# One sequence-mixing and expert layer on eight cores: the stack of split Q and K built by six strided DMAs in place of twelve, with another order of the steps

## The chip, the cores and the metric

The kernel runs on the 8 cores of one Trainium2 chip. The 32 sequences are shared out, four to a core; no core talks to another. The time is in device microseconds (us), that of the slowest core, and the profile shows the slowest core of one execution.

## The reference

x is 32 sequences of N = 256 tokens with D = 128 features, all in fp32. Cut to what is computed:

```python
def L0_attn(x):                       # gated slot attention, H = 8 heads of 16, M = 64 slots
    q, k, v = silu(x @ Wq), silu(x @ Wk), x @ Wv
    log_f = log_sigmoid(x @ Wf1 @ Wf2);  s = 1 - exp(log_f)
    ok = scan(hk -> hk * exp(g_t) + k_t s_t, read with q_t)
    ov = scan(hv -> hv * exp(g_t) + s_t v_t, read with softmax(ok))
    out = ov * sigmoid(x @ Wg1 @ Wg2)
    return rms_norm_by_head(out) * norm_w @ Wo
def L0_ffn(x):                        # causal attention, 16 heads of 8; then 8 experts, top 2
    x = x + causal_attention(layernorm(x))
    nx2 = layernorm(x)
    gates = softmax over the two largest of nx2 @ gate_W, 0 elsewhere
    return x + sum_e gates[e] * (gelu(nx2 @ fc1_w[e].T + fc1_b[e]) @ fc2_w[e].T + fc2_b[e])
x = layernorm(x + L0_attn(x))
x = layernorm(x + L0_ffn(x))
```

## The kernel before, in words

Each core does four sequences, and each sequence runs through three stages whose steps have names. **A0 to A3** are the gated slot attention of sequences 0 to 3, the two scans done in chunks: `proj`, `gf`, `kt`, `pt`, `gp` (projections and gates), `y`, `dv`, `yt`, `kty`, `ht` (states), `ok`, `softmax`, `qet`, `r`, `ov` (reads), `og`, `ot`, `pr`, `x1` (output, norm). **B0 to B3** are causal attention and gating: `x1c` and `nht` (norm and transpose), `pqk` (projections of Q, K and V), `sc0` to `sc11` (scores, only for each row's maximum), `mt`, `s0` to `s11` with `av0` to `av3` (transposed scores, exponential, product with V), `tr`, `at`, `pr2`, `nh2` (output and second norm), `lg`, `gate`, `gt`. **M0 to M3** are the experts, all eight on every token: 16 `up` units of four matmuls 128x256, `b2`, 16 `down` units, `end0` and `end1`. `W0.w` is a step of TensorE alone, one matmul whose result nobody reads.

The stages share two sets of buffers each. A0, A2 and A3 live in the tile `arena`, and A1 in the space that the expert weights `fc1s`, `hx`, `fc2s` fill later; B0, B1 and B2 use one attention lane (names ending in `_attn`), and B3 a second one that is cut out of `arena` once A3 is done. GpSimd (POOL) fills the second lane by memsets (`fill_attn`, L1389).

The order of everything is one table, the string SCHEDULE. `_order` splits it into steps, and `in_order` lets each engine go through the table and issue those steps for which it has a function:

```python
for part, step, i, unit in ORDER:
    if (part, step) in steps:
        steps[part, step](i, *unit)
```

So every engine issues its instructions in the table's order, and semaphores join the engines. An engine that waits for one step holds up all its later ones.

The part that the change rebuilds is the stack. Q and K are projected in fp32 and VectorE splits them in `pqk` (L1089 to L1105) into three bf16 parts, so that a sum of six products of parts, the pairs (p, r) with p + r < 3, gives a score at nearly fp32 accuracy. The head size is 8, so that six pairs make 48 contraction rows. TensorE wants the pairs of one head below each other in partitions: rows `8 * row` to `8 * row + 8` of `Qst` hold part p of pair `row` with (head, token) along the free axis, and `Kst` holds part r. Since the parts come with the features of Q and K on 128 partitions, SyncE (SP) moves them by DMAs between two tiles of SBUF, one for each pair and tensor:

```python
sp.dma_start(S.Qst[at], S.parts[:, part, 0, :]).then_inc(S.s_q_stack, 16)
```

That is 128 partitions of 512 bytes, written into eight neighbouring partitions. Twelve such DMAs make the stack of one B step, and `sc` on TensorE waits for all of them. Rows up to KMAX = 96 are multiplied; three more (96 to 98) later hold the row maxima, split likewise, which `mt` writes by a DMA. `sc` units are reduced by VectorE (`nmax_attn`, L1117), `s` units go through ScalarE's exponential (L1320).

On the other engines these lines come up below: `centre` (L909, VectorE, the last step of a norm), the state steps of A (L930 to L995, VectorE; L1442 and L1450, POOL), the gates of the experts (L1174 to L1180), the accumulation of the expert outputs (`acc`, L1206), and ScalarE's copies (L1282) and gelu (L1362). L511 is the helper that issues nearly every matmul on TensorE.

## Time and profile before

| What | us |
|---|---|
| median of 3 runs (lowest, highest) | 387.13 (386.25, 388.44) |
| the profiled execution's own time | 384.57 |
| its span, slowest core | 382.8 |
| spans of the 8 cores | 378.8 to 382.8 |
| TensorE busy (share of the span) | 323.5 (85%) |
| VectorE busy | 206.7 (54%) |
| ScalarE busy | 161.5 (42%) |
| GpSimd busy | 86.0 (22%) |

The span runs from the first to the last instruction on the slowest core, the profiled execution's own time also holds what lies around it, and the median is over other executions. Busy time counts an engine's work, and not its waits. In the chain of work that ended last TensorE has 63%, VectorE 22%, ScalarE 8%, and the DMAs 1%. The DMAs moved 11.18 MB in 11099 packets; 48 of the DMAs (64.0 KB each) are those of the stack.

In the rows further down PE is TensorE's matmul, PEld its weight load, DVE VectorE, ACT ScalarE, POOL GpSimd and SP SyncE; PEclk is the clock granted to TensorE, 1.00 being full speed, and "x4" counts instructions. A timeline row gives the start, the time to the end of the group, the engine, the line, the operation with the tiles it writes and reads, and in brackets the idle time ahead of it and what ended it.

### The profile page before, as it was taken

To read this page: it belongs to the slowest core of one execution; us is meant where nothing else is said; L and a number is where in the kernel's file an instruction comes from. 1 tells how busy PE (TensorE), PEld (TensorE's weight loads), DVE (VectorE), ACT (ScalarE), POOL (GpSimd) and SP (SyncE) were. 2 spreads that over 40 slices of the span, in tenths; PEclk is the share of its full clock that TensorE was granted. 3 is DMA by queue.
4 is the path that set the end of the run, shared out by engine and by line. 5 is a ranking of instruction groups with operands and counts; after the bars stand their busy time and mean duration, and the time that the engine had idled before them with its cause. 6 is when DMAs were issued, how large, how long until landed. Compare 5 with 4: busy or idle time off the path is not lost.

```text
span 382.8 us, 6913 instructions; the slowest of 8 cores (378.8 to 382.8 us)
## 1 busy us (share of the span) xinstructions
PE 323.5 (85%) x2812; PEld 252.0 (66%) x2812; DVE 206.7 (54%) x565; ACT 161.5 (42%) x288; POOL 86.0 (22%) x128
## 2 busy tenths in 40 slices
...
DMA packets 11099, 11.18 MB, mean 29 GB/s; under 512 B 892, under 2 KB 10300, under 8 KB 10812
## 3 DMA queue, kind: packets, MB, share of 16 engines
...
q14 instruction: 9, 0.07, 0.1%
HBM read 6.97 MB, written 0.52 MB: 20 GB/s over the span
## 4 chain that ended last, share of the span: by engine, by line
PE 63%; DVE 22%; ACT 8%; issue 3%; POOL 2%; DMA 1%; POOLq 0%; DVEq 0%; SPq 0%; ACTq 0%
PE ps L511 58%; ACT hx L1362 3%; POOL arena L1457 2%; DVE nmax_attn L1117 1%; DVE arena L995 1%; PE ps L591 1%; DVE arena L994 1%; PE ps L793 1%; DVE arena L990 1%; DMA k_proj<-in_k_proj 1%; DVE arena L983 1%; DVE arena L976 1%; ACT L1257 1%; PE ps L639 1%; DVE at_attn L909 1%
## 5 line engine op out<-in xcount | busy, mean ns | idle before, releaser
L511 PE MATMUL ps<-arena 64*64 64x64 f32 (+11 forms) x890 | 58.7, 265 | 7.5 <-DVE arena L930 3.8
L1362 ACT ACTIVATE hx<-ps,fc1bs 128x256 f32<-128x256 f32 x128 | 53.4, 473 | 22.8 <-PE ps L511 21.9
L511 PE MATMUL ps<-fc2s,hx 128*128 128x128 f32 x512 | 61.5, 275 | 1.7 <-DVE acc L1206 1.6
L511 PEld LDWEIGHTS ps<-fc2s,hx 128*128 128x128 f32 x512 | 59.6, 192 | 2.3 <-issue 2.0
L511 PEld LDWEIGHTS ps<-arena 64*64 64x64 f32 (+5 forms) x890 | 42.8, 153 | 17.6 <-issue 9.6
L1206 DVE SCALAR_TENSOR_TENSOR acc<-ps,gatesm,acc 128x128 f32<-128x128 f32 x64 | 22.2, 349 | 35.0 <-PE ps L511 34.8
L511 PE MATMUL ps<-k_masks 128*128 128x256 bf16 (+1 forms) x96 | 33.2, 346 | 0.0
L511 PE MATMUL ps<-nx2T_attn,fc1s 128*128 128x256 f32 x128 | 32.0, 390 | 0.4 <-ACT hx L1362 0.3
L1320 ACT ACTIVATE pT_attn<-ps 128x512 f32<-128x512 f32 x36 | 20.7, 598 | 26.9 <-PE ps L511 26.8
L1117 DVE TENSOR_REDUCE nmax_attn<-ps 128x2 f32<-128x512 f32 (+1 forms) x36 | 23.6, 687 | 6.7 <-PE ps L511 6.5
L511 PEld LDWEIGHTS ps<-nx2T_attn,fc1s 128*128 128x128 f32 x128 | 23.4, 195 | 4.3 <-ACT hx L1362 1.4
L511 PE MATMUL ps<-Kst_attn,Qst_attn 96*128 96x128 bf16 (+1 forms) x96 | 16.4, 284 | 5.3 <-DVE nmax_attn L1117 4.9
L1485 POOL TENSOR_TENSOR rstdm<-mvm,eps 128x2 f32<-128x2 f32 x4 | 0.8, 194 | 79.2 <-DVE mvm L1219 79.2
L511 PE MATMUL ps<-nx2T_odd,fc1s 128*128 128x256 f32 x64 | 17.4, 410 | 1.1 <-ACT hx L1362 0.9
L1282 ACT ACTIVATE arena<-arena 128x512 f32<-128x512 f32 x6 | 3.8, 632 | 32.1 <-DVE arena L995 32.1
L511 PEld LDWEIGHTS ps<-Kst_attn,Qst_attn 96*128 96x128 bf16 x96 | 8.1, 108 | 13.3 <-DVE nmax_attn L1117 9.0
L511 PE MATMUL ps<-arena,fc1s 128*128 128x256 f32 x64 | 16.0, 392 | 0.9 <-DVE acc L1206 0.4
L1423 POOL TENSOR_TENSOR arena<-arena,k_gates 128x512 f32<-128x512 f32 x12 | 12.5, 1060 | 15.2 <-DVE arena L919 11.0
L1450 POOL TENSOR_TENSOR arena<-arena 128x512 f32<-128x512 f32 x6 | 7.6, 1266 | 35.8 <-ACT arena L1282 35.8
L511 PE MATMUL ps<-Qst_attn,Kst_attn 99*128 99x256 bf16 (+1 forms) x96 | 15.5, 272 | 0.1
L511 PEld LDWEIGHTS ps<-nx2T_odd,fc1s 128*128 128x128 f32 x64 | 12.1, 206 | 4.2 <-ACT hx L1362 2.5
L511 PEld LDWEIGHTS ps<-arena,fc1s 128*128 128x128 f32 x64 | 10.9, 189 | 5.4 <-ACT hx L1362 2.8
...
## 6 DMA issues: line engine op xcount, KB each, us to landing
fc1s<-in_fc SPq DMA_DIRECT2D x1, 2048.0 KB, 7.4
fc2s<-in_fc SPq DMA_DIRECT2D x1, 2048.0 KB, 12.7
Qst_attn<-parts_attn SPq DMA_DIRECT2D x18, 64.0 KB
Kst_attn<-parts_attn SPq DMA_DIRECT2D x18, 64.0 KB
arena<-arena SPq DMA_DIRECT2D x12, 64.0 KB
...
```

The costliest lines, as they stand in the source:

```text
L511: return nc.tensor.matmul(o, l, r, start=start, stop=stop, skip_group_check=onto)
L591: last = nc.tensor.transpose(tiles(L.bank[1 + t], hp), tiles(L.Y[:, t, :], hp), ident[:])
L639: last = nc.tensor.transpose(tiles(L.bank[t], hp), tiles(L.thf[:, t, :], hp), ident[:])
L793: last = nc.tensor.transpose(tiles(S.bank[2], g), S.oT2[:, g, t * 128:(t + 1) * 128], ident[:])
L909: last = V.tensor_scalar(o[:, t, :], x[:, t, :], stats[:, t, 0:1], root[:, t:t + 1], ALU.subtract, ALU.mult)
L1117: V.tensor_reduce(o, S.bank[u % 2].rearrange("p (h n) -> p h n", h=n), AX_X, ALU.max).then_inc(S.s_s_max, 1)
L1206: V.scalar_tensor_tensor(acc[:, t, :], bank[6 + (u + 1) % 2][:, 0:128], gatesm[:, t, e:e + 1], acc[:, t, :], ALU.mult, ALU.add).then_inc(s ...
L1320: X.activation(S.pT[:, g % 2, w, :], S.bank[u % 2], ACT.Exp).then_inc(S.s_p_ready, 1)
L1362: last = X.activation(hx[:, e, f, :], bank[6 + (u + 1) % 2][:, k * N:(k + 1) * N], ACT.Gelu, bias=fc1bs[:, e * FC + f:e * FC + f + 1])
L1423: P.tensor_tensor(L.qbd[:, g], L.qk2[:, 0, t * 128:(t + 1) * 128].unsqueeze(1).broadcast_to([128, 4, 128]), headmask[:, 4 * g:4 * g + 4].u ...
L1450: P.tensor_tensor(L.thf[:, t, :], L.okE[:, t, :], L.E[:, t, :], ALU.mult).then_inc(L.s_qe_ready, 1)
L1457: P.tensor_tensor(L.rstdg[:], L.rstdg[:], neghalf[:], ALU.pow).then_inc(s_ms_root, 1)
```

## The change

The change has four parts.

1. **Six DMAs in place of twelve.** `Qst` and `Kst` become one tile `QK[128, NH, 2, N]`, Q and K side by side. A pair's parts of Q and K lie side by side as well (`rows`, a bf16 view of the first half of the tile `pT`, which otherwise holds the exponentials), so that one DMA with 1024 bytes on each of 128 partitions moves both. It writes partitions row, row + 12, row + 24 and so on, eight in all: the rows of a pair are no longer neighbours. The sum over the rows is the same one in another order, and KMAX stays 96. There is one semaphore `s_stack` in place of two. Each DMA waits for its parts, and three of them for copies.
2. **Copies on ScalarE.** A part that stands in several pairs has to lie in `rows` several times. VectorE writes each part once (pairs 0, 1 and 2, 4 and 5), and a new step `pqk` on ScalarE copies: two ACTIVATEs after the first part and one after the second, each 128x512 elements, counted in `s_dup_ready`. The pairs stand in another order for this.
3. **Other waits.** Since `rows` lies in `pT`, VectorE waits for the last `av` of the group before (`s_o2_ps`) ahead of its first cast; before it waited for that later, ahead of `vaug`, and for the stack DMAs ahead of the casts. `fill_attn` has six memsets in place of seven, over as many bytes.
4. **Another table.** SCHEDULE is replaced. `W0.w` stands in it twice in place of four times.

The core of the diff (the table's first line only):

```diff
-PAIRS = [(p, r) for p in range(PARTS) for r in range(PARTS - p)]
+PAIRS = [(0, 0), (1, 0), (0, 1), (1, 1), (2, 0), (0, 2)]
...
-A0.proj A1.proj A0.gf A0.kt A0.pt0 A1.gf A0.gp A1.kt A1.pt0 A1.gp A0.y0 A0.y1 W0.w0 A0.pt1 A1.y0 A1.y1 A1.pt1 A0.dv
+A0.proj A1.proj A0.gf A0.kt A0.pt0 A1.gf A0.gp A1.kt A1.pt0 A1.gp A0.y0 A0.y1 A0.pt1 A1.y0 A1.y1 A1.pt1 A0.dv A0.yt0
...
-            S.Qst = buf("Qst", [128, NH, N], BF16)
-            S.Kst = buf("Kst", [128, NH, N], BF16)
+            S.QK = buf("QK", [128, NH, 2, N], BF16)
             S.pT = buf("pT", [128, 2, 3, 512])
+            S.rows = S.pT[:, 0].rearrange("p w n -> p (w n)").bitcast(BF16).rearrange("p (r j n) -> p r j n", r=len(PAIRS), j=2)
             S.oT2 = buf("oT2", [128, G4, N])
             S.vaug = buf("vaug", [128, T, NH, 32])
-            S.parts = buf("parts", [128, PARTS, 2, N], BF16)
             S.qkf = buf("qkf", [128, 2, N])
...
-                for part in range(PARTS):
-                    sp.wait_ge(S.s_parts_ready, nth(attn_turn[b], PARTS, part + 1))
-                    for row, (p, r) in enumerate(PAIRS):
-                        at = slice(row * HD, (row + 1) * HD)
-                        if p == part:
-                            sp.dma_start(S.Qst[at], S.parts[:, part, 0, :]).then_inc(S.s_q_stack, 16)
-                        if r == part:
-                            sp.dma_start(S.Kst[at], S.parts[:, part, 1, :]).then_inc(S.s_k_stack, 16)
+                for row, (p, r) in enumerate(PAIRS):
+                    sp.wait_ge(S.s_parts_ready, nth(attn_turn[b], PARTS, max(p, r) + 1))
+                    if 0 < row < 4:
+                        sp.wait_ge(S.s_dup_ready, nth(attn_turn[b], 3, row))
+                    sp.dma_start(S.QK[row:KMAX:KMAX // HD].rearrange("p h j n -> p h (j n)"),
+                                 S.rows[:, row].rearrange("p j n -> p (j n)")).then_inc(S.s_stack, 16)
...
-                sp.dma_start(S.Qst[KMAX:KMAX + PARTS], S.mT[:]).then_inc(S.s_mx_stack, 16)
+                sp.dma_start(S.QK[KMAX:KMAX + PARTS, :, 0, :], S.mT[:]).then_inc(S.s_mx_stack, 16)
...
-                    pe.wait_ge(S.s_q_stack, STACKED * (attn_turn[b] + 1))
-                    pe.wait_ge(S.s_k_stack, STACKED * (attn_turn[b] + 1))
+                    pe.wait_ge(S.s_stack, STACKED * (attn_turn[b] + 1))
...
                 if attn_before[b] is not None:
-                    dve.wait_ge(S.s_q_stack, STACKED * attn_turn[b])
-                    dve.wait_ge(S.s_k_stack, STACKED * attn_turn[b])
-                V.tensor_copy(S.parts[:, 0], S.qkf[:]).then_inc(S.s_parts_ready, 1)
-                dve.wait_ge(S.s_parts_ready, nth(attn_turn[b], PARTS, 1))
-                own(V.tensor_tensor(S.qkf[:], S.qkf[:], S.parts[:, 0], ALU.subtract))
-                V.tensor_copy(S.parts[:, 1], S.qkf[:]).then_inc(S.s_parts_ready, 1)
-                dve.wait_ge(S.s_parts_ready, nth(attn_turn[b], PARTS, 2))
-                own(V.tensor_tensor(S.qkf[:], S.qkf[:], S.parts[:, 1], ALU.subtract))
-                V.tensor_copy(S.parts[:, 2], S.qkf[:]).then_inc(S.s_parts_ready, 1)
+                    dve.wait_ge(S.s_o2_ps, nth(attn_turn[b] - 1, G4, G4))
+                part = [S.rows[:, 0]] + [S.rows[:, k:k + 2].rearrange("p r j n -> p (r j) n")[:, 0:4:3, :] for k in (1, 4)]
+                V.tensor_copy(part[0], S.qkf[:]).then_inc(S.s_parts_ready, 1)
+                for p in (1, 2):
+                    dve.wait_ge(S.s_parts_ready, nth(attn_turn[b], PARTS, p))
+                    own(V.tensor_tensor(S.qkf[:], S.qkf[:], part[p - 1], ALU.subtract))
+                    V.tensor_copy(part[p], S.qkf[:]).then_inc(S.s_parts_ready, 1)
                 dve.wait_ge(s_pv_ps, nth(b))
-                if attn_before[b] is not None:
-                    dve.wait_ge(S.s_o2_ps, nth(attn_turn[b] - 1, G4, G4))
...
+            def pqk(b):
+                S = attn[b]
+                act.wait_ge(S.s_parts_ready, nth(attn_turn[b], PARTS, 1))
+                for j, row in ((1, 1), (0, 2)):
+                    X.activation(S.rows[:, row:row + 4:3, j, :], S.rows[:, 0:1, j, :].broadcast_to([128, 2, N]), ACT.Copy)\
+                        .then_inc(S.s_dup_ready, 1)
+                act.wait_ge(S.s_parts_ready, nth(attn_turn[b], PARTS, 2))
+                X.activation(S.rows[:, 3], S.rows[:, 1:3].rearrange("p r j n -> p (r j) n")[:, 0:4:3, :], ACT.Copy)\
+                    .then_inc(S.s_dup_ready, 1)
...
-                words = [x.rearrange("p h n -> p (h n)").bitcast(F32) for x in (S.Qst, S.Kst)]
-                fills = [(kept[b].gates, 0.0), (S.mparts, 0.0), (words[0][0:KMAX], 0.0), (words[1][0:KMAX], 0.0), (words[1][KMAX:128], ONES2),
+                words = S.QK.rearrange("p h j n -> p (h j n)").bitcast(F32)
+                fills = [(kept[b].gates, 0.0), (S.mparts, 0.0), (words[0:KMAX], 0.0),
+                         (words[KMAX:128].rearrange("p (h j n) -> p h j n", h=NH, j=2)[:, :, 1, :], ONES2),
                          (S.vaug, 0.0), (S.vaug[:, :, :, HD:HD + 1], 1.0)]
...
-N_ATTN_FILLED = 7
+N_ATTN_FILLED = 6
```

**Where the new table moves work.** Three places, each as the listing of one engine's instructions in order, before and after. In these rows `x2` counts equal instructions, and line numbers after the change are lower by some four to six.

VectorE, around the first reads of A2 and the casts of B0. `k_gates` and `arena` belong to A2, names in `_attn` to B0: L1089 to L1101 before (L1085 to L1097 after) are B0's `pqk`, L957 (L953) is A2's `y` and L941 (L937) A2's `pt1`. Before:

```order
L1089 TENSOR_SCALAR qkf_attn<-ps,k_attn 128x256
L1090 TENSOR_SCALAR qkf_attn<-ps,k_attn 128x256
L1095 CAST parts_attn<-qkf_attn 128x512
L1097 TENSOR_TENSOR qkf_attn<-qkf_attn,parts_attn 128x512
L1098 CAST parts_attn<-qkf_attn 128x512
L1100 TENSOR_TENSOR qkf_attn<-qkf_attn,parts_attn 128x512
L1101 CAST parts_attn<-qkf_attn 128x512
L1105 TENSOR_TENSOR vaug_attn<-ps,bvB 128x32x8
L957 SCALAR_TENSOR_TENSOR arena<-arena 128x512 x2
L941 TENSOR_TENSOR arena<-ps,k_gates 128x512
```

After:

```order
L953 SCALAR_TENSOR_TENSOR arena<-arena 128x512 x2
L937 TENSOR_TENSOR arena<-ps,k_gates 128x512
L1085 TENSOR_SCALAR qkf_attn<-ps,k_attn 128x256
L1086 TENSOR_SCALAR qkf_attn<-ps,k_attn 128x256
L1093 CAST pT_attn<-qkf_attn 128x512
L1096 TENSOR_TENSOR qkf_attn<-qkf_attn,pT_attn 128x512
L1097 CAST pT_attn<-qkf_attn 128x2x256
L1096 TENSOR_TENSOR qkf_attn<-qkf_attn,pT_attn 128x512
L1097 CAST pT_attn<-qkf_attn 128x2x256
L1099 TENSOR_TENSOR vaug_attn<-ps,bvB 128x32x8
```

A2's three instructions have moved from behind the casts of B0 to ahead of them.

TensorE, from A3's `gf` to its `gp`. `nh_attn` is read by B1's `nht`, `at_attn` by B0's `nh2`, `k_gsa` by A3's `gp`; `fc1s` is read by M0's `up` units. Before:

```order
L511 MATMUL ps<-k_gates,arena 128x512 x2
L511 MATMUL ps<-k_proj 128x128
L549 MATMUL ps<-k_gates,arena 128x128 x2
L511 MATMUL ps<-k_attn,aT_attn 128x128 x2
L511 MATMUL ps<-arena 64x256 x4
L702 MATMUL ps<-k_gates,nh_attn 128x128 x2
L817 MATMUL ps<-k_gates,at_attn 128x128 x2
L511 MATMUL ps<-arena,k_gsa 128x512 x2
L511 MATMUL ps<-k_attn,nx2T_attn 128x8 x2
```

After:

```order
L508 MATMUL ps<-k_gates,arena 128x512 x2
L546 MATMUL ps<-k_gates,arena 128x128 x2
L508 MATMUL ps<-k_attn,aT_attn 128x128 x2
L508 MATMUL ps<-arena 64x256 x4
L813 MATMUL ps<-k_gates,at_attn 128x128 x2
L508 MATMUL ps<-nx2T_attn,fc1s 128x256 x2
L508 MATMUL ps<-arena,k_gsa 128x512 x2
L699 MATMUL ps<-k_gates,nh_attn 128x128 x2
L508 MATMUL ps<-nx2T_attn,fc1s 128x256 x4
```

The filler (`k_proj`) is gone, B1's `nht` has moved behind A3's `gp`, and M0.up0 ahead of it.

VectorE, where the second half of the kernel begins: the gates of B1 (L1174 to L1180) and the maxima of B2's scores (L1117, then L1111). Before:

```order
L909 TENSOR_SCALAR arena<-arena 128x128 x2
L1174 TENSOR_SCALAR gd_attn<-gd_attn 128x2
L1175 RECIPROCAL gd_attn<-gd_attn 128x2
L1176 TENSOR_TENSOR gd_attn<-gd_attn 128x2
L1178 TENSOR_SCALAR gates_odd<-k_attn,topf_attn,gd_attn 128x8
L1179 TENSOR_SCALAR oh_attn<-k_attn,topf_attn,gd_attn 128x8
L1180 TENSOR_TENSOR gates_odd<-gates_odd,oh_attn 128x8
L1178 TENSOR_SCALAR gates_odd<-k_attn,topf_attn,gd_attn 128x8
L1179 TENSOR_SCALAR oh_attn<-k_attn,topf_attn,gd_attn 128x8
L1180 TENSOR_TENSOR gates_odd<-gates_odd,oh_attn 128x8
L1117 TENSOR_REDUCE nmax_attn<-ps 128x4 x4
```

After:

```order
L1058 BN_AGGR arena<-arena 128x2 x2
L1111 TENSOR_REDUCE nmax_attn<-ps 128x4
L1200 SCALAR_TENSOR_TENSOR acc<-ps,gatesm,acc 128x128 x4
L1111 TENSOR_REDUCE nmax_attn<-ps 128x4 x2
L905 TENSOR_SCALAR arena<-arena 128x128 x2
L1111 TENSOR_REDUCE nmax_attn<-ps 128x4
L1153 COPY lg_attn<-ps 128x16
```

Three of B2's maxima now stand ahead of B3's `centre` (L909, then L905), and B1's gates have moved behind the tenth.

## Rows read from the trace of the kernel before

**Rows 1.** Windows by stage: start:end, length, busy (count) of each engine, PEclk, DMA, GB/s.

```profile
40.00:60.00 20.00, 15.84 (x266) 11.31 (x265) 18.76 (x34) 3.99 (x7) 4.22 (x4) 1.00 0.01 2
111.00:132.00 21.00, 16.63 (x189) 10.14 (x189) 17.85 (x38) 2.59 (x5) 2.53 (x2) 0.76 0.58 205
176.00:212.00 36.00, 33.73 (x384) 26.86 (x382) 27.09 (x59) 22.10 (x43) 5.39 (x8) 1.00 0.20 24
232.00:259.00 27.00, 19.20 (x123) 15.71 (x122) 20.20 (x58) 5.78 (x12) 8.92 (x11) 0.87 0.26 30
259.00:345.00 86.00, 84.26 (x708) 71.28 (x705) 44.56 (x155) 45.23 (x96) 3.97 (x8) 1.00 0.11 14
```

**Rows 2.** Timeline of SP's queue, first and last of twelve stack DMAs of B1.

```profile
178.00 0.66 SPq L479 DMA_DIRECT2D Qst_attn<-parts_attn  x1
...
185.28 0.61 SPq L479 DMA_DIRECT2D Qst_attn<-parts_attn  x1
```

**Rows 3.** Windows of the DMAs alone: start:end, length, PEclk, DMA share, GB/s.

```profile
179.00:180.00 1.00, 1.00 0.25 67
182.00:191.00 9.00, 1.00 0.60 61
191.00:192.00 1.00, 1.00 0.23 24
```

**Rows 4.** Timeline of VectorE, B1's `pqk`: casts of parts one and three.

```profile
177.50 0.43 DVE L1095 CAST parts_attn<-qkf_attn 128x512 bf16<-128x512 f32 x1
...
179.96 0.52 DVE L1101 CAST parts_attn<-qkf_attn 128x512 bf16<-128x512 f32 x1
```

**Rows 5.** Timeline of TensorE's weight loads, the first of B1's scores.

```profile
192.88 0.23 PEld L511 LDWEIGHTS ps<-Kst_attn,Qst_attn 96*128 96x128 bf16 x4 [0.32 <-DMA Qst_attn<-parts_attn]
```

**Rows 6.** Timeline of ScalarE: a copy of 128x512, and a table load.

```profile
48.83 0.63 ACT L1282 ACTIVATE arena<-arena 128x512 f32<-128x512 f32 x1 [9.36 <-DVE arena L995]
...
186.08 1.28 ACT L1282 ACT_TABLE_LOAD   x1
```

**Rows 7.** Timeline of VectorE and POOL, the first state steps of A0 and A1.

```profile
40.51 0.42 DVE L973 TENSOR_TENSOR arena<-ps,arena 128x256 f32<-128x256 f32 x1 [6.45 <-PE ps L511]
...
36.71 2.23 POOL L1442 TENSOR_TENSOR hx<-k_gsa,fc2s 128x128 f32<-128x128 f32 x6
```

**Rows 8.** Timeline of TensorE, A2.dv.

```profile
101.11 3.19 PE L511 MATMUL ps<-k_gsa,arena 128*128 128x4 f32 x16 [3.25 <-DVE arena L941]
```

**Rows 9.** Timeline of TensorE and VectorE, B1.nht, `centre`, B0.nh2.

```profile
164.13 0.41 PE L702 MATMUL ps<-k_gates,nh_attn 128*128 128x128 f32 x2 [1.78 <-DVE nh_attn L909]
164.24 2.06 DVE L909 TENSOR_SCALAR at_attn<-x_attn,mv_attn,rstd_attn 128x128 f32<-128x128 f32 x2
166.36 0.66 PE L817 MATMUL ps<-k_gates,at_attn 128*128 128x128 f32 x2 [1.81 <-DVE at_attn L909]
```

**Rows 10.** Timeline of three engines, 229.6 to 256: waits, memsets, one `up` unit.

```profile
234.09 6.85 PE L511 MATMUL ps<-fc2s,hx 128*128 128x128 f32 x56 [1.59 <-DVE acc L1206]
...
242.23 0.44 PE L817 MATMUL ps<-k_gates,at_attn 128*128 128x128 f32 x2 [1.29 <-DVE at_attn L909]
...
244.24 7.54 POOL L1389 MEMSET arena<- 128x256 f32 x7
...
247.00 0.44 PE L702 MATMUL ps<-k_gates,arena 128*128 128x128 f32 x2 [1.00 <-DVE arena L909]
...
249.15 1.43 DVE L1178 TENSOR_SCALAR gates_odd<-k_attn,topf_attn,gd_attn 128x8 f32<-128x8 f32 x1
...
249.26 1.13 PE L511 MATMUL ps<-nx2T_odd,fc1s 128*128 128x256 f32 x4 [0.93 <-ACT hx L1362]
...
253.18 0.61 PE L511 MATMUL ps<-Kst_attn,Qst_attn 96*128 96x128 bf16 x4 [2.79 <-DVE nmax_attn L1117]
```

**Rows 11.** Windows, A3's `kt` to B0's `nh2` (columns as rows 1).

```profile
154.00:166.00 12.00, 6.29 (x36) 3.95 (x36) 6.99 (x21) 6.70 (x9) 6.40 (x10) 1.00 0.00 0
```

**Rows 12.** The page's DMA issues: the first expert weights, KB, us to landing.

```profile
fc1s<-in_fc SPq DMA_DIRECT2D x1, 2048.0 KB, 7.4
```

More of the change, by code:

```diff
@@ L71 @@
-A2.ht2 A1.x1 B0.sc0 B0.sc1 A2.ok0 B0.sc2 B0.sc3 A2.ok1 B0.sc4 B0.sc5 B0.sc6 B0.sc7 B0.sc8 B0.sc9 B0.sc10 A2.softmax0
-A2.softmax1 A2.qet0 A2.qet1 B0.sc11 A2.r0 B0.mt A2.r1 A2.ov0 A2.ov1 B0.s0 A2.og B0.s1 B0.s2 B0.s3 B0.s4 B0.av0 B0.s5
-B0.s6 W0.w2 B1.x1c B0.s7 A2.ot B0.s8 A2.pr B0.av1 B0.s9 B0.s10 B0.av2 A2.x1 B0.s11 A3.proj B0.av3 B0.tr0 B0.tr1 B0.at
-A3.gf W0.w3 A3.kt B0.pr2 A3.pt0 B1.nht B0.nh2 A3.gp B0.lg M0.up0 M0.up1 A3.y0 A3.y1 A3.pt1 B1.pqk A3.dv A3.yt0 A3.yt1
-B0.gate M0.up2 A3.kty0 A3.kty1 A3.kty2 M0.up3 M0.up4 A3.ht0 M0.up5 A3.ht1 A3.ht2 A3.ok0 A3.ok1 A3.softmax0 A3.softmax1
@@ L81 @@
-M1.up0 M1.up1 B3.nht B1.gate B2.sc0 B2.sc1 M1.up2 B2.sc2 B2.sc3 M1.up3 B2.sc4 B2.sc5 M1.up4 B2.sc6 B2.sc7 M1.up5
-B2.sc8 B2.sc9 M1.up6 B2.sc10 B2.sc11 M1.up7 B1.gt M1.up8 M1.up9 B2.mt B3.pqk M1.up10 M0.end0 M1.up11 M1.up12 M1.up13
-M1.up14 M1.up15 M0.end1 B2.s0 B2.s1 M1.b2 M1.down0 M1.down1 B2.s2 M1.down2 M1.down3 B2.s3 B2.s4 B2.av0 B2.s5 B2.s6
-M1.down4 B2.s7 B2.s8 B2.av1 B2.s9 B2.s10 B3.sc0 B3.sc1 M1.down5 B3.sc2 B3.sc3 B2.av2 B3.sc4 B3.sc5 M1.down6 B3.sc6
-B3.sc7 M1.down7 B3.sc8 B3.sc9 M1.down8 B3.sc10 B3.sc11 M1.down9 B2.s11 M1.down10 B2.av3 B3.mt M1.down11 B2.tr0
```

56 lines of the change are left out of this document (33 added, 23 removed).

## Prediction, made before the changed kernel ran

> **What bounds the kernel now.** I read the windows by stage first [rows 1]. From 259 us on TensorE is busy 84.26 of 86 us: there only work counts, and every wait removed earlier moves the end by its own length. The time to be had lies before: 16.63 of 21 us in 111 to 132, where VectorE is busy 17.85 and is the limit, 33.73 of 36 in 176 to 212, and 19.20 of 27 in 232 to 259, with a granted clock of 0.87. From 40 to 60 VectorE is busy 18.76 of 20 us.
>
> Then the stack. For head group B1 the queue issues its twelve DMAs from 178.00 to 185.9, 0.61 to 0.66 us each [rows 2]. The reader is to see that the data end much later: they flow at 61 GB/s with a steady 0.60 of the engines busy, begin near 179.6 (0.25 in the slice from 179, against 0.60) and end in the slice 191 to 192 [rows 3]. The first part is cast at 177.50, 0.43 us, so that the stack is whole about 13.5 us after it [rows 4]. The first scores of B1 start at 192.88, after 0.32 us of waiting for the stack [rows 5]. So the order in the table covers that delay: TensorE hardly waits for the DMAs themselves, it has other work meanwhile. The waits that do stand are elsewhere, and the question is what the new order makes of them.
>
> **The change part by part.**
>
> *The stack itself.* Twelve DMAs of 64 KB (eight neighbouring partitions, packets of 512 bytes) become six of 128 KB (eight partitions twelve apart, packets of 1024); the bytes stay 12 x 65,536 = 786 thousand. The queue issues 6 x 0.62 = 3.7 us instead of 7.9 [rows 2]. What the data take is in no row, so I bound it: at the pace of now, 61 GB/s, they take 12.9 us and nothing is gained; at best the data keep up with the issues and take 3.7. Half as many packets at the present time for each would be 6.4 us. I take a stack that is whole 6.5 us after the first cast, near the best end: part three comes 2.46 after part one starts and takes 0.52 [rows 4], two issues of 0.62 stand behind it, the data lag their issue by 1.6 as now [rows 2, 3], and the last of them take an issue's length. That is 7 us less for each of the four groups. The Trainium skill, SBUF — State Buffer, section "Door 1: The DMA port swizzle", says that eight neighbouring partitions reach two ports of about 27 GB/s, and rows twelve apart would reach eight; the 61 GB/s here are near two ports' worth, and by the page a DMA of 128 KB would take 0.6 us, an estimate from its figure, with the same sum.
>
> *The copies on ScalarE.* Three for each group, four groups: 12 x 0.63 us, the row of a 128x512 copy-sized ACTIVATE between SBUF tiles [rows 6]. Where they fall ScalarE is busy 2.59 of 21, 22.10 of 36 and 5.78 of 27 us [rows 1], so the 7.6 us cost nothing in sum; if it were full they would cost all of it. But it works in order and now waits at `pqk` for VectorE's first two parts. Queued behind are A2.dv, A3.dv, B1.at and M1.up4. For A3.dv and B1.at that is about 1 us each, since the third copy ends some 2.3 us after VectorE starts its casts; TensorE has up3, or down7 and down8, to do meanwhile. Bounds 0 to 2, I take 0.5. Three further table loads stand in ScalarE's order, 1.28 us each [rows 6]; they too fall into its idle time, and without that cover they would cost 3.8. VectorE's B1.pqk and B2.pqk now wait for the last `av` of the group before already ahead of the first cast, since the parts lie in `pT`; that `av` stands several steps earlier on TensorE, so I cost it at nothing. The casts, the accumulations behind them and TensorE's scores would wait if it came late.
>
> *A0 and A1.* VectorE's first state step of A0 starts at 40.51, after 6.45 us idle for TensorE [rows 7]. In the new order A1.dv and A1.yt no longer stand ahead of A0.kty0 on TensorE. POOL's factors for A0 are ready when it goes on to A1's at 36.71, so the gain is at most 3.8 us; it is at least 0, since VectorE then has the same work for both lanes and is nearly full [rows 1]. I take 1.5: the A1 steps that filled its queue come later now.
>
> *A2 and B0.* TensorE waits 3.25 us before A2.dv for VectorE's L941, which stands behind the whole of B0.pqk's casts [rows 8]. The new order puts A2.y and A2.pt1 ahead of B0.pqk, but A1.og ahead of both, and B0.pqk's second half on TensorE still waits for VectorE's `qkf`. Following the new order by these durations, A2.dv starts 0.6 us earlier, and B0.sc0 (now before A2.kty2) at about 108 with its stack whole at about 107. VectorE's 17.85 of 21 us behind it are the same reductions in another order. Bounds 3 gained, 1 lost; I take 1.0 gained.
>
> *A3, B0's end, M0.up0.* Now B1.nht waits 1.78 and B0.nh2 1.81 us; the second waits for a `centre` of VectorE that takes 2.06 us for two instructions [rows 9]. The new order drops B1.nht from between, so that one wait of 3.9 us takes the place of two, and puts M0.up0 before A3.gp. A3's chain then runs about one unit later (four matmuls, 1.13 us in the trace [rows 10]), with one unit more done. Bounds 0 to 3 lost; I take 1.0 lost.
>
> *176 to 212.* TensorE is at 94% [rows 1]; at most the 2.3 us idle can go, and A3's later chain can add 1.5. I take 0.
>
> *232 to 259.* Here the waits are 1.59, 1.29, 1.00, 0.93 and 2.79 us, 7.6 in all [rows 10]. The last two come from one cause: POOL's memsets for the second attention lane hold VectorE's small instructions (1.43 us for one on 8 columns), B1.gate stands ahead of B2's first reductions, and TensorE stands at the third scores. After it the clock is at its half level: 0.87 over 27 us is 7.0 us at half, which at 19.20 busy of 27 is 2.5 us of TensorE's time [rows 1]. In the new order B2.sc0 comes before M0.down12, sc1 and sc2 before B3.nht, and B1.gate only after B2.sc9. By hand these waits remain: 1.5 at M0.down9 behind B2.pqk, 0.7 at down11, 1.4 at B1.nh2, 1.0 for B3.nht, whose `centre` still meets the memsets, and 0.4 for B1.at: 5.0 of 10.1 us. Gain 5.1, bounds 2 and 9.
>
> Of W0's four single matmuls two remain, a saving of 0.6 us at most, set against the clock below. Sum: 0.5 - 1.5 - 1.0 + 1.0 + 0 - 5.1 = -6.1 us. The profiled execution took 384.57 us (span 382.8 and 1.8 around it), so 378.5; the median of the runs lies 2.56 above it: **381.0 us**, alone within 375 to 385.
>
> **The rivals.**
>
> *No change, 386.5.* The short stack has nowhere to act, since the old order had covered it [rows 5] and VectorE or TensorE is full in three of the stages [rows 1]; and the waits after 232 are rebuilt, because ScalarE's copies for B2 stand ahead of B1.at's and VectorE's casts ahead of the accumulations. Then that term shrinks from 5.1 to about 0.5, and the others leave the sum at -1.5 at most; I take half of it, 0.6. For it: TensorE's wait behind B2.pqk is there before and after. Against it: the 2.79 us and the half clock behind it depend on B1.gate standing first, and it does not any more.
>
> *Slower by the clock, 390.* In 154 to 166 the granted clock stays at 1.00, though TensorE is busy only 6.29 of 12 us [rows 11]; a filler matmul, W0.w3, stands in A3.gf there. It is gone, and the two waits become one of 3.9 us. If the clock falls to its 1.2 GHz level at A3.gf, these 6.3 us of work take twice as long, on the chain to B0.nh2 and A3.gp. With the gains of A0 and A2 lost too, to the same cause on the thin stretches before, this makes 381.0 + 6.3 + 2.5 = 389.8. It decides when over half of that work is doubled, at a clock of about 0.7. For it: the new order has less work for TensorE in this window. Against it: a single filler is little beside the transposes there.
>
> *The stack is not faster, 399.* If the engines and not the destination partitions set the pace, the 12.9 us stay. The scores now stand 7 to 9 us after the first cast, so TensorE, in order, would wait 5 to 6 us at B0, B1 and B2 and some at B3, 18 in all, on 381.0. For it: the engines show 0.60 busy at a poor 61 GB/s [rows 3], and eight destination rows remain eight. Against it: 2 MB of expert weights land in 7.4 us [rows 12], so that the engines can go far above that. The Trainium skill, DMA: Bandwidth & Descriptors, section "Why small descriptors are slow (HBM only)", says that transfers within SBUF do not suffer from small packets; by it the larger packets alone would bring nothing, and no run here has shown it yet.
>
> **How the numbers follow.** The forecast has 0.62, no change 0.17, the clock 0.14, the stack 0.07. One can tell 0.5%, 1.9 us, from no change. Faster by more than that: nearly all of the forecast and a little of the second case, 0.64; within it 0.15; slower 0.21. The range of 8 in 10 goes from 375 to 391: it takes in the lower bounds of the A0 and 232 terms, all of the second case and the clock case, and leaves out the last and the tail below.
>
> **What would show each step.** The stack: six issues in 3.7 us and data ended within 7 us of the first cast. A0: L973's counterpart starts near 39. A2: no 3.25 us wait before A2.dv. A3: one wait of about 3.9 us before B0.nh2, at clock 1.00. After 232: no wait above 1.6 us on a reduction and no stretch at half clock; the end then comes by 5 us earlier than the start of M1.up. I am wrong if B0.sc0 or B1.sc0 waits for the stack by more than 2 us, or if the half-clock time before 259 grows.

## The result, and the profile after

The changed kernel takes 369.97 us (median of 4 runs, 369.5 to 370.75) against 387.34 us (median of 4 runs of the kernel before, 386.25 to 388.44): a ratio of 0.957, with a 95% interval of 0.9534 to 0.9605. The profiled execution took 369.5 us, its span is 367.3. The forecast was 381.0 us, within 375 to 391: the direction holds, and the gain is 17.4 us where 6.1 were forecast, outside the range. In some executions of these kernels the cores of one die or both show a lower clock and the time is longer: ratios and quoted ranges leave those out, medians do not.

The page's busy times of the kernel after, by engine:

```profile
PE 311.5 (85%) x2808; PEld 243.1 (66%) x2808; DVE 201.3 (55%) x565; ACT 171.4 (47%) x303; POOL 86.0 (23%) x126
```

This row holds most of the answer. TensorE runs the same matmuls as before less a few (2808 against 2812; two of W0.w's four steps are gone), and is busy 12.0 us less (323.5 before). Its idle time, span less busy, went from 59.3 to 55.8, by 3.5. So of the 15.5 us between the two spans some 12 are the same work done in less time, and 3.5 are waits that went. What makes equal matmuls shorter here is the granted clock; the sum behind the table by stages shows it.

Windows of the kernel after, at the places that answer to those of [rows 1] (same columns):

```profile
40.00:60.00 20.00, 16.10 (x279) 11.37 (x278) 18.83 (x32) 4.53 (x8) 7.51 (x9) 0.99 0.01 2
104.00:125.00 21.00, 14.69 (x209) 9.88 (x208) 18.91 (x43) 3.22 (x6) 3.43 (x4) 0.99 0.58 205
170.00:203.00 33.00, 32.16 (x349) 24.17 (x348) 26.07 (x60) 21.79 (x45) 4.77 (x8) 1.00 0.09 26
223.00:250.00 27.00, 21.75 (x157) 18.52 (x156) 22.30 (x62) 13.73 (x26) 8.88 (x10) 1.00 0.14 41
250.00:330.00 80.00, 78.71 (x679) 68.05 (x678) 40.67 (x155) 43.99 (x92) 3.65 (x8) 1.00 0.04 11
```

Around A2's reads and B0's scores the clock is 0.99 where it was 0.76, and after B1 it is 1.00 where it was 0.87. VectorE is as full as before in the first two stages (18.83 and 18.91 us); that did not change.

To see where the time came from I took, on each of the eight cores, the start of the first matmul of three steps that cut the program at the same set of steps in both tables (A1.qet1, about 1 us, and the fillers aside), and for each stage the windows' busy time and clock. Medians over the cores, in us; "at half" is the time at the lower clock level, worked out as 2 x (1 - PEclk) x length with the clock unrounded:

| Stage | length before, after | TensorE idle | TensorE busy | at half | forecast for the stage |
|---|---|---|---|---|---|
| start to A2.proj | 75.3, 71.8 | 22.3, 21.6 | 53.0, 50.1 | 23.8, 18.5 | -1.5 |
| A2.proj to A3.proj | 74.6, 69.2 | 11.7, 10.5 | 62.9, 58.9 | 37.6, 29.3 | -1.0 |
| A3.proj to M2.up0 | 158.6, 152.6 | 17.0, 14.4 | 142.0, 138.3 | 13.7, 6.8 | -3.6 |
| M2.up0 to the end | 72.0, 71.8 | 8.0, 7.9 | 64.0, 63.9 | 1.2, 1.3 | 0 |

The waits that went are 4.6 us in the sum; the time at half clock fell by 20.4 us, and TensorE's busy time by 10.7. If each busy microsecond at the lower level is counted as half of one, the median core's TensorE does 288.8 us of work before and 287.9 after, out of 321.6 and 311.2 us busy. The work is the same to 0.9 us; the rest of the difference is the clock.

The stack itself, B1's group: SP's queue (first row), and the DMAs alone in slices (start:end, length, PEclk, DMA share, GB/s):

```profile
171.53 4.51 SPq L477 DMA_DIRECT2D QK_attn<-pT_attn  x6
```

```profile
172.00:173.00 1.00, 1.00 0.06 13
173.00:177.00 4.00, 1.00 0.49 146
177.00:178.00 1.00, 1.00 0.52 172
178.00:179.00 1.00, 1.00 0.06 18
```

VectorE, ScalarE and TensorE at the same place (timelines):

```profile
171.03 0.43 DVE L1093 CAST pT_attn<-qkf_attn 128x512 bf16<-128x512 f32 x1
...
171.90 1.13 ACT L1305 ACTIVATE pT_attn<-pT_attn 128x512 bf16<-128x512 bf16 x2
172.94 0.61 ACT L1308 ACTIVATE pT_attn<-pT_attn 128x512 bf16<-128x512 bf16 x1
...
178.80 0.43 PEld L508 LDWEIGHTS ps<-QK_attn 96*128 96x128 bf16 x4
```

The data end in the slice from 178, a little over 7 us after the first cast, where it was about 14 [rows 3, 4], and flow at 146 to 172 GB/s instead of 61. The last of the six is reported landed at 178.75, 7.7 us after the first cast; in the kernel before the last of the twelve is reported at 192.84, 15.3 us after it, and the 0.32 us of waiting in [rows 5] is for that. The first scores follow at 178.80 and wait for nothing, with 0.05 us to spare. The three copies take 1.74 us, about as forecast (three times 0.63).

The copies of two other groups do hold TensorE up. ScalarE at B2's copies and the step behind them, and TensorE's waits there and behind B3's copies:

```profile
223.37 1.15 ACT L1305 ACTIVATE pT_attn<-pT_attn 128x512 bf16<-128x512 bf16 x2 [6.56 <-DVE pT_attn L1093]
224.55 0.63 ACT L1308 ACTIVATE pT_attn<-pT_attn 128x512 bf16<-128x512 bf16 x1
225.09 0.37 ACT L1341 ACTIVATE aT_attn<-ps 128x256 f32<-128x256 f32 x1
...
225.51 0.71 PE L508 MATMUL ps<-k_attn,aT_attn 128*128 128x128 f32 x4 [1.10 <-ACT aT_attn L1341]
...
248.81 1.99 PE L508 MATMUL ps<-nx2T_odd,fc1s 128*128 128x256 f32 x8 [1.24 <-ACT hx L1368]
```

The first wait is B1.at's, which the kernel before does not have; the second is for a gelu of M1 (L1368) behind B3's three copies.

### The profile page after: what moved, and what is told of

The parts are those of the page before. It is cut to its first block, busy times and chain, and to the rows that moved or that the text cites. A ratio compares the mean times of both kernels' runs of the same rounds, so it can differ in the third digit from the quotient of the medians.

```text
span 367.3 us, 6903 instructions; the slowest of 8 cores (363.7 to 367.3 us)
## 1 busy us (share of the span) xinstructions
PE 311.5 (85%) x2808; PEld 243.1 (66%) x2808; DVE 201.3 (55%) x565; ACT 171.4 (47%) x303; POOL 86.0 (23%) x126
## 4 chain that ended last, share of the span: by engine, by line
PE 59%; DVE 21%; ACT 14%; issue 2%; POOL 1%; DMA 1%; POOLq 0%; SPq 0%; ACTq 0%; DVEq 0%
PE ps L508 55%; ACT hx L1368 4%; DVE nmax_attn L1111 3%; ACT L1368 2%; DMA k_proj<-in_k_proj 1%; DVE arena L990 1%; DVE arena L991 1%; ACT L1251 1%; DVE arena L986 1%; PE ps L789 1%; DVE arena L979 1%; POOL arena L1464 1%; DVE at_attn L905 1%; DVE arena L998 1%; DVE acc L1200 1%
## 5 line engine op out<-in xcount | busy, mean ns | idle before, releaser
L508 PE MATMUL ps<-arena 64*64 64x64 f32 (+11 forms) x890 | 57.1, 259 | 7.0 <-DVE arena L926 3.3
L1368 ACT ACTIVATE hx<-ps,fc1bs 128x256 f32<-128x256 f32 x128 | 53.1, 471 | 13.1 <-PE ps L508 12.4
L508 PEld LDWEIGHTS ps<-arena 64*64 64x64 f32 (+5 forms) x890 | 41.2, 148 | 17.7 <-issue 11.3
L1200 DVE SCALAR_TENSOR_TENSOR acc<-ps,gatesm,acc 128x128 f32<-128x128 f32 x64 | 22.3, 350 | 41.5 <-PE ps L508 41.3
L508 PE MATMUL ps<-nx2T_attn,fc1s 128*128 128x256 f32 x128 | 32.8, 395 | 1.5 <-ACT nx2T_attn L1349 0.7
L508 PE MATMUL ps<-QK_attn 96*128 96x128 bf16 (+3 forms) x192 | 28.9, 257 | 3.3 <-DVE nmax_attn L1111 2.6
L508 PE MATMUL ps<-k_masks 128*128 128x256 bf16 (+1 forms) x96 | 30.8, 321 | 0.0
L508 PEld LDWEIGHTS ps<-QK_attn 96*128 96x128 bf16 (+1 forms) x192 | 15.1, 102 | 15.3 <-DVE nmax_attn L1111 8.2
L1111 DVE TENSOR_REDUCE nmax_attn<-ps 128x2 f32<-128x512 f32 (+1 forms) x36 | 23.4, 682 | 1.9 <-PE ps L508 1.7
L508 PE MATMUL ps<-nx2T_odd,fc1s 128*128 128x256 f32 x64 | 15.5, 380 | 1.2 <-ACT hx L1368 1.2
```

What stands on the lines that cost most here:

```text
L508: return nc.tensor.matmul(o, l, r, start=start, stop=stop, skip_group_check=onto)
L1111: V.tensor_reduce(o, S.bank[u % 2].rearrange("p (h n) -> p h n", h=n), AX_X, ALU.max).then_inc(S.s_s_max, 1)
L1200: V.scalar_tensor_tensor(acc[:, t, :], bank[6 + (u + 1) % 2][:, 0:128], gatesm[:, t, e:e + 1], acc[:, t, :], ALU.mult, ALU.add).then_inc(s ...
L1368: last = X.activation(hx[:, e, f, :], bank[6 + (u + 1) % 2][:, k * N:(k + 1) * N], ACT.Gelu, bias=fc1bs[:, e * FC + f:e * FC + f + 1])
```

## The experiments

Each kernel was compared with the kernel before on the same chip; times are medians, ratios are over the kernel before with their 95% interval.

**Table and stack apart.** Two kernels cross the parts of the change: the code of before with the new SCHEDULE, and the new code with the old one.

```diff
 e1: the code of before
-SCHEDULE of before
+SCHEDULE of the change
 e2: the code of the change
-SCHEDULE of the change
+SCHEDULE of before
```

> The twelve DMAs, parts and waits of before, with the new table. Theory A (the new table needs the short stack): the new table puts the first scores 8.4 us after the first cast (96.59 to 105.04 for B0 in the changed kernel's trace), the old stack is whole 13.5 us after it, so TensorE waits some 5 us at B0, B1 and B2 and something at B3, 15 to 20 us in all: 382 to 390, no faster than before by more than 1%. Theory B (the table alone brings the gain, the stack is hidden under any table): 370 to 373, with no wait on a stack DMA above 1 us.

> The six DMAs and ScalarE's copies with the table of before (W0.w four times). Theory A: the old table covers the stack, 0.32 us of waiting at B1, so the short stack alone brings 0 to 2 us: 385 to 388. Theory B says the same, 385 to 388. Theory C (the stack itself is the gain, by freeing queues or VectorE's waits): 370 to 377.

| | old table | new table |
|---|---|---|
| twelve DMAs | 1 (386.23) | 1.0474, 1.0427 to 1.0522 (404.76) |
| six DMAs | 1.0104, 1.0073 to 1.0136 (390.84) | 0.957, 0.9534 to 0.9605 (369.97) |

Neither part brings anything alone: the stack alone loses 1%, the table alone 4.7%, and both together win 4.3%. Theory A held on the sign of e1 alone: e1 came out above its range (404.76 against 382 to 390), and e2, expected to gain 0 to 2 us, lost 1% (390.84 against 385 to 388). TensorE's timeline in e1, the first scores of B0, B1, B2 and B3:

```profile
110.16 0.58 PE L511 MATMUL ps<-Kst_attn,Qst_attn 96*128 96x128 bf16 x4 [6.36 <-DMA Qst_attn<-parts_attn]
...
190.92 0.61 PE L511 MATMUL ps<-Kst_attn,Qst_attn 96*128 96x128 bf16 x4 [7.09 <-DMA Qst_attn<-parts_attn]
...
253.16 0.61 PE L511 MATMUL ps<-Kst_attn,Qst_attn 96*128 96x128 bf16 x4 [7.04 <-DMA Qst_attn<-parts_attn]
...
286.53 0.61 PE L511 MATMUL ps<-arena 96*128 96x128 bf16 x4 [10.61 <-DMA arena<-arena]
```

These are 31 us of waiting. The waits are longer than the 5 us expected, since the last DMA of B1's stack is reported landed 15.3 us after the first cast and not 13.5. Behind a wait the work is slower too. Windows of e1 around the second one (columns as above), and its page row:

```profile
176.00:183.50 7.50, 6.80 (x45) 5.82 (x44) 6.95 (x20) 5.43 (x12) 3.04 (x6) 1.00 0.48 59
183.50:190.90 7.40, 0.32 (x2) 0.00 (x0) 1.26 (x3) 0.84 (x2) 0.00 (x0) 0.72 0.49 46
190.90:197.00 6.10, 6.08 (x37) 4.40 (x39) 2.98 (x5) 2.12 (x3) 0.00 (x0) 0.50 0.00 0
197.00:204.00 7.00, 6.85 (x81) 4.12 (x77) 5.33 (x9) 0.99 (x2) 1.27 (x1) 1.00 0.01 2
```

```profile
PE 321.4 (80%) x2808; PEld 252.4 (63%) x2808; DVE 200.2 (50%) x565; ACT 165.0 (41%) x291; POOL 87.1 (22%) x128
```

TensorE stands from 183.5 to 190.9, the clock falls to its lower level meanwhile, and the 6.1 us behind the wait run at 0.50: work of some 3 us takes 6. Over the span e1 has 25.8 us more idle time than the changed kernel (81.6 against 55.8), and the same 2808 matmuls take 9.9 us longer. A wait of 7 us costs about 10 here.

e2's loss stands mostly behind the copies. On the median core, whose whole span is 3.7 us longer, e2 takes 162.0 us from A3.proj to M2.up0 against 158.6 before. TensorE's waits that end with ScalarE are 5.9 us in this stage against 1.6; on the seventh core three of them, of 0.85, 1.10 and 1.91 us, are for steps that stand behind the copies of B1 (and a table load), B2 and B3 in ScalarE's order. The other waits are 1.1 us less.

**What makes the stack short.** Two kernels vary the change's own DMAs.

```diff
 e3
-sp.dma_start(S.QK[row:KMAX:KMAX // HD].rearrange("p h j n -> p h (j n)"),
+sp.dma_start(S.QK[row * HD:(row + 1) * HD].rearrange("p h j n -> p h (j n)"),
              S.rows[:, row].rearrange("p j n -> p (j n)")).then_inc(S.s_stack, 16)
 e4
-    sp.dma_start(S.QK[row:KMAX:KMAX // HD].rearrange("p h j n -> p h (j n)"),
-                 S.rows[:, row].rearrange("p j n -> p (j n)")).then_inc(S.s_stack, 16)
+    for j in range(2):
+        sp.dma_start(S.QK[row:KMAX:KMAX // HD, :, j, :], S.rows[:, row, j, :]).then_inc(S.s_stack, 16)
...
```

In e4 the count of `s_stack` for which TensorE waits (`STACKED`) is doubled as well.

> The changed kernel, but each of the six DMAs writes eight neighbouring partitions (8 row to 8 row + 8) with the same 1024-byte packets and the same issues. If the destination partitions set the pace, the stack takes 12 us again and the kernel is as slow as the new table over the old stack, 380 to 390. If packet size or the number of DMAs sets it, the stack stays whole 6 to 7 us after the first cast and the time 369 to 372.

> The changed kernel with twelve DMAs of 512-byte packets (Q and K apart) into rows 12 partitions apart. If the destination partitions set the pace, the data keep up with twelve issues of 0.62 to 0.75 us, the stack is whole 9 to 11 us after the first cast, TensorE waits 1 to 2 us at three groups: 371 to 376. If packet size sets it, the data take 12 us as before: 380 to 390.

e3 measured 404.72 us (1.0477, 1.0431 to 1.0523), the same as e1 and above its 380 to 390; e4 381.96 (0.987, 0.9821 to 0.9919). B1's stack DMAs in e3, then in e4 (slices as before, with SP's queue ahead of e4's):

```profile
179.00:189.00 10.00, 0.91 0.58 65
189.00:191.00 2.00, 0.50 0.43 47
```

```profile
174.81 8.04 SPq L478 DMA_DIRECT2D QK_attn<-pT_attn  x12
...
176.00:183.00 7.00, 1.00 0.36 96
183.00:184.00 1.00, 1.00 0.41 114
```

Six DMAs of 1024-byte packets into eight neighbouring partitions flow at 65 GB/s, hardly better than twelve of 512 bytes (61, [rows 3]), though they are issued in 4.51 us. Spread 12 partitions apart, the small packets flow as fast as they are issued: 65,536 bytes every 0.67 us is 98 GB/s, and 96 to 114 is measured. So whether the destination partitions are neighbours or 12 apart sets the pace, the packet size does not, and behind that the number of issues does; no other distance was run. The Trainium skill, SBUF — State Buffer, section "Door 1: The DMA port swizzle", says that DMA bandwidth depends on how many of SBUF's 16 ports the partitions reach; by its rule eight neighbours reach two and rows 12 apart eight. Its figure of about 27 GB/s for a port would make 54 for two, an estimate from that page, and 61 to 65 were measured, somewhat more. The Trainium skill, DMA: Bandwidth & Descriptors, section "Why small descriptors are slow (HBM only)", holds that transfers within SBUF do not suffer from small packets; e3 and e4 agree.

In e4 TensorE waits 2.05 us for B1's stack and 1.77 for B2's, about as expected, but the time is 382, not 371 to 376. The median core is 14.4 us longer than in the changed kernel, 12.9 of it from A3.proj to M2.up0: 5.1 us more of waits, and 7.7 us longer matmuls with 23.9 us at half clock instead of 6.8.

**Which stage of the table.** The new code throughout; in q1 the steps up to A2.proj, in q2 those from A2.proj to A3.proj, in q3 those from B1.nh2 to B2.mt stand in the old order, in q6 only the steps around B1.gate, and e5 lacks the two fillers.

```diff
 q6
-B1.nh2 B3.x1c B2.sc0 M0.down12 M0.down13 M0.down14 M0.down15 B2.sc1 B2.sc2 M1.up0 M1.up1 B3.nht B2.sc3 B1.lg B2.sc4
...
+B1.nh2 B3.x1c M0.down12 M0.down13 M0.down14 M0.down15 B1.lg M1.up0 M1.up1 B3.nht B1.gate B2.sc0 B2.sc1 B2.sc2 B2.sc3 B2.sc4
...
 e5
-B0.x1c W0.w0 W0.w1 A2.pt0
+B0.x1c A2.pt0
```

> The changed kernel with the first stage in the order of before: all steps up to A2.proj as in the old table (its W0.w0 and W0.w1 too), the rest as in the new one. In the medians over the cores this stage is 3.5 us shorter in the changed kernel (A2.proj at 71.75 against 75.27). If that gain belongs to the stage's order and is passed on, 372.5 to 374.5, with the granted clock between A0.gp and A0.r0 down from 0.91 to 0.88 and less than 1 us more of idle time there. If it is given back later (VectorE full in the A2 stage), 369 to 371.

> The changed kernel with the steps from A2.proj to A3.proj in the order of before (W0.w2 in place of W0.w0 and W0.w1). The stage is 5.9 us shorter in the changed kernel. Theory D (the clock: the waits there shorten by 1.5 us, but some 8 us less are spent at half clock): 374 to 377, with the half-clock time between A2.pt0 and A2.dv back near 9 us and idle time only 1 to 2 us up. Theory E (idle time: A2.dv's wait for VectorE and the reductions' waits): the idle time of the stage rises by 4 us or more. Theory F (the gain is not of this stage): 369 to 371.

> The changed kernel with the steps from B1.nh2 to B2.mt in the order of before (B1.gate ahead of B2's first scores, B3.pqk behind B2.mt). If the term after 232 us is what I forecast (5.1) or what the trace shows from B1.tr0 to M2.up0 (4.5), 373.5 to 376, with a wait of 2 to 3 us on B2's maxima behind B1.gate and half clock after it. If the short stack and not the order of these steps took the waits away, 369 to 371.

> The changed kernel without its two filler matmuls ahead of A2.pt0. If they are what holds the granted clock at 0.97 from A2.pt0 to A2.dv (0.70 in the kernel before), the clock there falls below 0.85 and the time is 372 to 375. If the order of the working steps does it, the clock stays above 0.93 and the time is 369 to 370.5.

> The changed kernel with B1.lg, B3.nht and B1.gate ahead of B2.sc0 to sc3, as in the table of before, and B3.pqk left where the new table has it, so that B3's stack keeps its lead. If the order around B1.gate is worth what I forecast after 232 us, TensorE waits 2 to 3 us for B2's maxima, spends 5 to 7 us at half clock behind it, and the time is 373 to 375.5. If the M1 units cover VectorE's delay, 369 to 371.

q1: 0.9658 (0.9551 to 0.9766), runs of 373.2 to 373.7 us. The old first stage costs 3.3 us on the median core, the stage behind it is 1.2 longer, and this is passed on: the median span over the cores is 369.55 against 365.35. The interval of the ratio overlaps with that of the changed kernel; the spans of the cores carry the reading, seven of eight of which (368.8 to 371.0) lie above the changed kernel's longest, 367.3.

q2: 375.11 us, 0.9681 (0.9545 to 0.9817). In time this is theory D, though the interval overlaps with the changed kernel's; in shape it is not. The median core loses only 1.5 us (366.80); the cores now differ among themselves from 362.9 to 373.0 us, and the slowest decides. Windows of the first and the third core of q2, the same 15 us of the same program (columns as above):

```profile
80.00:95.00 15.00, 10.22 (x89) 7.51 (x89) 9.64 (x19) 7.56 (x9) 5.17 (x4) 0.91 0.17 53
```

```profile
80.00:95.00 15.00, 12.55 (x96) 8.32 (x92) 6.21 (x14) 8.62 (x10) 5.95 (x7) 0.66 0.01 2
```

One core has 0.91 and is 362.9 us long, faster than any core of the changed kernel; the other 0.66 and 373.0. In the old order of this stage the clock is a matter of the core; in the new one the spans are nearly the same on all (363.7 to 367.3).

The old order alone does not lose the clock, however. Its stage, A2.proj to A3.proj, takes 70.5 us on the median core of q2, against 74.6 in the kernel before and 75.4 in e2, where it stands behind the old first stage. With the new order it takes 69.2 in the changed kernel and 69.8 to 70.7 in e5, q3, q5 and q6, which differ from the changed kernel there by two fillers at most, and 70.4 in q1, behind the old first stage. The clock from A2.pt0 to A2.dv says the same: 0.84 to 1.00 on six cores of q2 and 0.70 on two; 0.69 or 0.70 on seven cores of e2 and 0.97 on one; 0.87 to 1.00 on all cores of the changed kernel and of q1. So the 5.4 us that this stage gained are lost on most cores only when both stages stand in the old order, and on some when this one does.

q3 tells nothing of its question: the mixed table puts B3.sc0 one `up` unit behind B3.pqk, TensorE waits 7.86 us for B3's stack, and the one run that counts, of 385.05 us, gives no ratio. q6 asks it without that fault: 0.9727 (0.9644 to 0.981), 373.7 to 377.6 us. The median core (370.80) is 5.5 us longer than in the changed kernel, 4.5 of it in the stage of the edit, A3.proj to M2.up0. TensorE's timeline in q6, and its windows there:

```profile
242.07 0.40 PE L508 MATMUL ps<-QK_attn 96*128 96x128 bf16 x4 [3.32 <-DVE nmax_attn L1111]
```

```profile
236.00:242.00 6.00, 2.66 (x18) 1.75 (x17) 5.59 (x20) 3.52 (x7) 4.17 (x4) 1.00 0.00 1
242.00:248.00 6.00, 5.79 (x31) 3.96 (x32) 3.47 (x7) 1.31 (x4) 0.00 (x0) 0.72 0.00 0
```

The wait for B2's maxima and the half clock behind it are back, as [rows 10] showed them. e5: 370.39 us (range 369.0 to 371.6), 0.9575 (0.9461 to 0.9689): the fillers of the change bring nothing that can be measured in the time. The clock from A2.pt0 to A2.dv is 0.86 to 1.00 over e5's cores, a little lower in the median than in the changed kernel (0.89 against 0.97) and far from the 0.70 of before, so the order of the working steps holds most of it.

**Fillers where TensorE waits.** If low clock is the price of waits, matmuls that nobody needs should pay when they stand in the waits. q7 puts 14 ahead of A0.ot, q5 14 ahead of B0.nh2, q8 both.

```diff
 q7
-A0.og A0.ot
+A0.og W0.w20 W0.w21 W0.w22 W0.w23 W0.w24 W0.w25 W0.w26 W0.w27 W0.w28 W0.w29 W0.w30 W0.w31 W0.w32 W0.w33 A0.ot
 q5
-A3.pt0 B0.nh2
+A3.pt0 W0.w2 W0.w3 W0.w4 W0.w5 W0.w6 W0.w7 W0.w8 W0.w9 W0.w10 W0.w11 W0.w12 W0.w13 W0.w14 W0.w15 B0.nh2
```

> The changed kernel with 14 filler matmuls (0.22 us each at full clock, 3.1 us) between A3.pt0 and B0.nh2, where TensorE waits 3.74 us and then runs at half clock for some 7 us. Theory G (the wait itself costs nothing more than the low clock behind it): the clock stays at 1.00 from 150 to 170 us and the time falls by 1.5 to 2.5 us, to 367.5 to 368.5. Theory H (the clock falls there for what went before): the clock is as now and the time 369.5 to 371.

> The changed kernel with 14 filler matmuls ahead of A0.ot, where TensorE waits 4.66 us at half clock already, in a half-clock stretch from 57 to 77 us. If the fillers bring the clock back, A2.proj and what follows run at full clock and the time falls by 1.5 to 2.5 us, to 367.5 to 368.5. If the stretch has its cause ahead of the wait (A0.r0, 88 matmuls of 64x16), the clock stays at half and the fillers cost 0 to 1.5 us: 370 to 371.5.

> The changed kernel with both sets of 14 fillers, ahead of A0.ot and ahead of B0.nh2. The fillers ahead of A0.ot alone brought 2 us; those ahead of B0.nh2 made the way from A3.pt0 to A3.dv 1.75 us shorter in the median core and the kernel no faster, since the slowest core had lost its clock in the A2 stage. If the two gains add up on the slowest core, 366 to 367.5 (ratio 0.948 to 0.951). If the slowest core still loses its clock between, 368 to 370 (0.953 to 0.957).

q7: 368.09 us, 0.9528 (0.9459 to 0.9598); q5: 370.29, 0.9608 (0.9543 to 0.9672); q8: 367.67, 0.9523 (0.9478 to 0.9567). Windows of A2's start in the changed kernel, then in q7; and of A3's `gp` in the changed kernel, then in q5:

```profile
72.00:82.00 10.00, 8.12 (x35) 5.95 (x36) 4.94 (x18) 3.53 (x6) 4.36 (x8) 0.76 0.08 26
```

```profile
72.00:82.00 10.00, 7.84 (x100) 5.58 (x100) 5.93 (x22) 5.63 (x7) 5.83 (x11) 1.00 0.11 28
```

```profile
158.00:170.00 12.00, 10.87 (x40) 6.96 (x41) 4.74 (x17) 8.74 (x13) 0.25 (x1) 0.72 0.00 0
```

```profile
158.00:170.00 12.00, 10.50 (x62) 7.88 (x61) 5.63 (x21) 10.31 (x14) 0.00 (x0) 1.00 0.01 1
```

In both places the clock goes to 1.00 and more matmuls fit into the window. In q7 A2.dv starts 2.0 us earlier on the median core (93.11 against 95.15); in q5 the way from A3.pt0 to A3.dv shrinks from 16.3 to 14.6 us. Yet q5 is no faster: on its slowest core the clock from 82 to 95 us is 0.66 against 0.87 to 1.00 on the cores of the changed kernel, and that takes the gain back. In time theory H's 369.5 to 371 came true, in mechanism theory G's clock of 1.00. In q8 the median span is 361.8 us, 3.5 below the changed kernel's, and the slowest core 365.0, only 2.3 below. Its 367.67 us lie between the two times expected. q8's ratio is the lowest of all, but its interval overlaps with that of the changed kernel, as q7's does: neither is a proven gain.

The Trainium skill, TensorE: Matmul & The Clock Gate, section "Part 1: The HAM clock gate", states that the lower clock is the default and that activity releases it; q5 and q7 agree: the clock rose from 0.72 to 1.00 and from 0.76 to 1.00.

## Why the prediction was wrong

**The stack** was right in kind and nearly in size: data ended a little over 7 us after the first cast (6.5 forecast), six issues in 4.51 us (3.7 forecast; 0.75 each, not 0.62), paced by the destination partitions and not by packets (e3, e4). The rival with the old stack gave the right order of size: 399 against 404.72 in e3 and 404.76 in e1, with waits of 6.4 to 10.6 us in e1 where I had 5 to 6, as I took the end of the data for the moment at which TensorE is released.

**The copies** cost more than the 0.5 us forecast (bounds 0 to 2): TensorE waits 1.10 us behind them at B1.at and 1.24 at M1, where the kernel before had 0.93 for ScalarE [rows 10]. B1's cost nothing to be seen, as TensorE has units to do beside them. In e2 waits behind them account for most of the loss.

**A0 and A1**: the start of A0's state steps moved as forecast (near 39; 38.35), 1.5 of 3.5 us was foreseen. The waits gave 0.6 only; 2.9 are shorter busy time, which my sum did not price. q1 shows that the stage's order makes it.

**A2 and B0** is the step that failed: "Bounds 3 gained, 1 lost; I take 1.0 gained" against 5.4 to 5.9 us. I followed the order by durations of the trace before, taken at the clock that they had there, and priced waits alone. The waits gave 1.2 us; the other 4.0 are the matmuls themselves, with 8.3 us less at half clock. My bound took the clock as given, so it could not hold this. Of the 11 us that the forecast lacked 4.4 are this term, 2.0 the one of A0, and 2.4 the sum of those between A3.proj and M2.up0. As q1 and q2 show, the 5.4 us are not this stage's order alone. The range took in the good ends of the A0 and 232 terms alone; with every term at its good end the sum is 369.

**From the profiled execution to the median** the sum added 2.56 us, as before. In the changed kernel the median lies 0.47 above the profiled execution (369.97 and 369.5), so 2.1 us of the miss are here. That fits cores that differ less among themselves: 363.7 to 368.6 us in the four executions of the changed kernel.

**A3** held in time: from A3.proj to A3.dv 1.3 us lost, 1.0 forecast, with one wait ahead of B0.nh2 (3.9 us forecast):

```profile
158.39 0.49 PE L813 MATMUL ps<-k_gates,at_attn 128*128 128x128 f32 x2 [3.74 <-DVE at_attn L905]
```

The sign "at clock 1.00" held up to the end of the wait only: from 158.6 on the clock is at half for 6.8 us. It is so in the kernel before as well, from 166.4 on, just behind the window of [rows 11].

**After 232** held in kind and size: forecast 5.1, of which 2.5 for the clock; q6, which puts the order around B1.gate back, costs 4.5 in this stage on the median core. It is the only place where I gave the clock a price. That 4.9 us of waits are left, against 5.0 by hand, is partly luck: the waits of 1.5 and 0.7 us at M0.down9 and down11 did not come, B1.at waits 1.10 and not 0.4, and 1.24 behind B3's copies were not in the list. The whole stage from A3.proj to M2.up0 gained 6.0 where the terms made 3.6.

**The rival by the clock** had the right quantity and the wrong sign: I asked whether the new table would lose the clock at A3.gf, and never what it would get back at A0, A2 and B0, where the kernel before had some 60 us at half level.

**No change** fell: the short stack has "nowhere to act" under the old table, where e2 shows it to cost 1%, but without it the new table loses 4.7% (e1).

Open: which of the moved steps in the A0 and A2 stages lift the clock, and why the same order keeps it on some cores and loses it on others. e5 rules out the fillers as the main cause, q2 the idea that the old A2 order always loses it. Each reading by stage comes from one traced execution of a kernel.
